# Turning the level-one and level-two signature features once a tile instead of twice

## The chip, the cores and the metric

The kernel runs on one core of a Trainium2 chip. The metric is the device time of one execution in microseconds (us), the median of several runs. A core has TensorE (PE in the rows; PEld is its weight load), VectorE (DVE), ScalarE (ACT), GpSimd (POOL) and SyncE (SP), which here only issues DMAs.

## The reference

The input is 64 sequences of 64 time steps with 7 channels. The model is one audio block in three parts: a path signature of depth 4 with a linear map on top, an attention layer that works through lambda maps, and a mixture of eight experts. Only the signature is touched here:

```
x  = concat([time, inp])                      # C = 8 channels
dx = x[:, 1:] - x[:, :-1]                     # 63 steps
levels 1..4 are running sums of outer products: 8, 64, 512 and 4096 numbers per token
sig = concat(level1, level2, level3, level4)
h   = sig @ W.T + b                           # 128 outputs per token
```

There are 64 x 63 = 4032 tokens.

## The kernel before, in words

**Tiles.** Two sequences, 126 tokens, make a tile; the signature stage runs over 32 tiles. A tile has its tokens on the partitions. Levels 2 and 3 are made there by outer products on VectorE and GpSimd and by prefix sums that TensorE takes with a triangular matrix. Level 4 is never formed: the 512 features of level 3 (tile `A3`), 64 of level 2 and 8 of level 1 (tile `A2X`) are turned so that features lie on the partitions, multiplied with weights for 8 channels at a time, and VectorE adds the 8 results of 128 columns into `Z`, each scaled by one channel of the step (`combine`, lines 549 to 560; rows of L554 and L556). A last prefix sum over tokens gives h (L711, read by VectorE in L587).

**Two halves of every number.** TensorE multiplies rounded fp32r numbers, so each operand is held as a rounded high part and a low part (value minus high part). A product is high*high + high*low + low*high. ScalarE makes the high parts by a copy that rounds (`Ah`, `AT`, `INCh`, `W1h`), VectorE or GpSimd the low parts by a subtraction (`Al`, `INCl`, `W1l`, and the low rows inside `AT`).

**The small features.** For levels 1 and 2 the parts share one pair of matmuls per half. ScalarE lays the features of a tile out in `AXs` (`tails`, L413), TensorE turns `AXs` into the PSUM area `psB` (`turn_rows`, L663 and L664), ScalarE copies `psB` to `AT` (`high_rows`, L428) and VectorE overwrites some rows of `AT` with the low part (`low_rows`, L518). `AT[:, u, 0]` holds level 2 high on partitions 0 to 63 and level 2 low on 64 to 127; `AT[:, u, 1]` holds level 2 high again (for the low weights), level 1 with the constant 1 twice, and level 1 low on partitions 96 to 103. `WT` holds the weights that belong to these rows.

**Turns and halves.** TensorE's own order in a step k is: half 0 of tile k (14 matmuls of 512 columns, L687), L711 for tile k-1, the turns of tile k+1 (four of `A3`, L660, then `AXs`), L719 for q, k and v of tile k-2, half 1 of tile k (14 more), the level-3 prefix sum of tile k+2 (L653, L654), and three turns for tiles k-2 and k-1 (L729, L730, L734). The order is written out by hand; each engine runs its own instructions in order and waits on semaphores. Steps 0 to 11 and 30 to 34 are unrolled, 12 to 29 run in loops.

**Side work.** In 16 of the steps the expert weights are split too: ScalarE copies 512 columns to `W1h` (L470) right after `XT` (L461), which waits for TensorE's L734, and GpSimd then subtracts (`W1l`, L377). GpSimd also makes `TOP` (L334), `INCl` (L343) and `HB` (L366). VectorE makes the level-3 increments `INC` from two tiles in SBUF (L503).

**Semaphores at the change.** `at_done` counts the turns of `AXs`, `ah_ready` ScalarE's copies of a tile (before: `Ah` and `AT`, two a tile), `al_ready` VectorE's three subtractions. TensorE starts half 0 when `ah_ready` is complete for the tile and its ninth matmul when `al_ready` is.

Of the kernel before, what the change touches and what calls it, by code (L numbers as in the profile page):

```python
# [7 lines left out]
f32 = mybir.dt.float32  # L8
# [3 lines left out]
ALU = mybir.AluOpType  # L12
ACT = mybir.ActivationFunctionType
# [3 lines left out]
C = 8  # L17
NT, TOK = 32, 126
# [3 lines left out]
C3, C2 = C ** 3, C ** 2  # L22
TAIL = C2 + C + 1
# [133 lines left out]
def signatures(nc, m):  # L157

    K, ident_t, before, upto_now, PV, eps, carrier = (m[n] for n in "K ident_t before upto_now PV eps carrier".split())
# [6 lines left out]
    with ExitStack() as ctx:  # L166
        def sb(name, shape, dt=f32):
            return ctx.enter_context(nc.sbuf_tensor(name, shape, dt))
# [8 lines left out]
        A2X = sb("A2X", [TOK, NT, TAIL])  # L177
        INC, A3, TOP = sb("INC", [TOK, C3]), sb("A3", [TOK, C3]), sb("TOP", [TOK, 2, C3])
        INCh, INCl, BFh = sb("INCh", [TOK, C3], f32r), sb("INCl", [TOK, C3], f32r), sb("BFh", [TOK, TOK], f32r)
        AXs = sb("AXs", [TOK, 2, C2 + 128])  # L180
        Ah, Al = (sb(n, [128, 2, NCH, TOK], f32r) for n in ("Ah", "Al"))
        AT = sb("AT", [128, 2, 2, TOK], f32r)
        WR = sb("WR", [128, 2, 2, 512])
# [20 lines left out]
        psS3 = PS[0][0:TOK, :]  # L204
        psT = PS[1][:, 0:NCH * TOK].rearrange("p (c s) -> p c s", c=NCH)
        psU = [PS[2 + h][0:TOK, :].rearrange("p (d o) -> p d o", d=4) for h in range(2)]
        psB = PS[4][:, 0:2 * TOK].rearrange("p (c s) -> p c s", c=2)
        psQT, psVT = PS[5][:, 0:TOK], PS[5][0:DK, 128:128 + TOK]
        psH = PS[6][0:TOK, 0:F]
        psX, psQKV = PS[7][:, 0:TOK], PS[7][0:TOK, 128:128 + QKV]  # L210
# [192 lines left out]
        @block.scalar  # L403
        def _(act):
            def high(c, to):
                act.wait_ge(wsig_in[c], 16)
                act.activation(to, raw[c], ACT.Copy).then_inc(w_hi, 1)

            def tails(t, u):
                wait_from_one(act, at_done, t - 1)  # L410
                for lo, hi, to, n in ((0, C2, 0, 2), (C2, TAIL, 2 * C2, 2), (C2, C2 + C, C2 + 96, 1)):
                    part = A2X[:, bass.ds(t, 1), lo:hi]
                    act.activation(AXs[:, u, to:to + n * (hi - lo)].rearrange("p (n c) -> p n c", n=n),  # L413
                                   part.broadcast_to([TOK, n, hi - lo]), ACT.Copy).then_inc(ax_ready, 1)
                wait_from_one(act, z_ready, t - 1)
                act.activation(Vt[:, u], tile(V, t), ACT.Copy).then_inc(vt_ready, 1)

            def inc_high(t):
                act.wait_ge(inc_ready, t + 1)
                wait_from_one(act, s3_done, t)  # L420
                act.activation(INCh[:], INC[:], ACT.Copy).then_inc(inch_ready, 1)  # L421

            def high_rows(t, u):
                act.wait_ge(tt_done, t + 1)
                wait_from_one(act, u1_done, t - 1)
                act.activation(Ah[:, u], psT, ACT.Copy).then_inc(ah_ready, 1)
                act.wait_ge(at_done, t + 1)
                act.activation(AT[:, u], psB, ACT.Copy).then_inc(ah_ready, 1)  # L428

            act.wait_ge(const_in, 16)  # L430
            act.activation(BFh[:], before, ACT.Copy).then_inc(first_copies, 1)
            act.wait_ge(c_ready, 1)
            act.activation(A2X[:, :, C2:C2 + C], C2h[:], ACT.Copy).then_inc(first_copies, 1)
            high(0, Wh[:, 0])
            inc_high(0)
            high(1, Wh[:, 1])
            act.wait_ge(consts_set, 3)
            act.wait_ge(first_copies, 2)
            act.wait_ge(a2_ready, 1)
            tails(0, 0)  # L440
            inc_high(1)
            for c in (2, 3):
                high(c, Wh[:, c])
            high_rows(0, 0)
            for c in range(2):
                high(NCH + c, WT[:, c])

            def step(k, u):
                w = 1 - u
                if on(k + 1, 0, NT):  # L450
                    tails(k + 1, w)
                if on(k + 2, 0, NT):
                    inc_high(k + 2)
                if on(k + 1, 0, NT):
                    high_rows(k + 1, w)
                if on(k - 1, 0, NT):
                    act.wait_ge(mv_ready, k)
                    act.activation(SD[:, w, 0:1], MV[:, w, 1:2], ACT.Sqrt, bias=eps[0:TOK, :]).then_inc(sd_ready, 1)
                    act.wait_ge(xt_done, k)
                    wait_from_one(act, qkv_done, k - 2)  # L460
                    act.activation(XT[:, w], psX, ACT.Copy).then_inc(xt_ready, 1)  # L461

            def shared_high():
                act.wait_ge(early_in, 16 * 5)
                act.activation(S1h[:], SR1, ACT.Copy).then_inc(s_split, 1)

            def w1_high(j, u):

                act.wait_ge(w1_in[u], (j - OPENED) * 16 + 16)
                act.activation(W1h[:, bass.ds(j - OPENED, 1), I * u:I * u + I].rearrange("p e i -> p (e i)"), WRW[:, u],  # L470
                               ACT.Copy).then_inc(w1_hi, 1)
            run_steps(act, step, after={1: shared_high, 6: lambda: act.wait_ge(a2_ready, 4), 11: lambda: act.wait_ge(a2_ready, 8)},
                      extra=w1_high, first=OPENED)
            act.wait_ge(bn_ready, 1)
            act.activation(bnt[0:DK, 1:2], mvv[:, 1:2], ACT.Sqrt, bias=eps[0:DK]).then_inc(sdv_ready, 1)
            act.wait_ge(bn_ready, 2)
            act.activation(bnt[:, 0:1], mvq[:, 1:2], ACT.Sqrt, bias=eps[:]).then_inc(sdv_ready, 1)

        @block.vector
        def _(dve):  # L480
# [30 lines left out]
                dve.tensor_tensor(A3[:], psS3, TOP[:, u], ALU.add).then_inc(a3_ready, 1)  # L511

            def low_rows(t, u):
                dve.wait_ge(ah_ready, 2 * t + 1)
                dve.tensor_tensor(Al[:, u], psT, Ah[:, u].bitcast(f32), ALU.subtract).then_inc(al_ready, 1)
                dve.wait_ge(ah_ready, 2 * t + 2)
                for lo, hi, c in ((64, 128, 0), (96, 96 + C, 1)):
                    dve.tensor_tensor(AT[lo:hi, u, c], psB[lo:hi, c], AT[lo:hi, u, c].bitcast(f32), ALU.subtract).then_inc(al_ready, 1)  # L518

            def weight_low(c):  # L520
                dve.wait_ge(w_hi, c + 1)
# [119 lines left out]
        def _(pe):  # L641
# [14 lines left out]
            def turn_rows(t, u):  # L656
                pe.wait_ge(a3_ready, t + 1)
                wait_from_one(pe, al_ready, 3 * t)
                for c in range(NCH):
                    ins = pe.transpose(psT[:, c], A3[:, 128 * c:128 * c + 128], ident_t)  # L660
                ins.then_inc(tt_done, 1)
                pe.wait_ge(ax_ready, 3 * t + 3)
                pe.transpose(psB[:, 0], AXs[:, u, 0:128], ident_t)  # L663
                pe.transpose(psB[:, 1], AXs[:, u, C2:C2 + 128], ident_t).then_inc(at_done, 1)  # L664

            def half(k, u, h, done):

# [30 lines left out]
            def step(k, u):  # L698
                w = 1 - u
                if on(k, 0, NT):  # L700
                    pe.wait_ge(ah_ready, 2 * (k + 1))
                    wait_from_one(pe, c0_done, k)
                    half(k, u, 0, u0_done)
                drain(k, 0)
# [950 lines left out]
```

## Time and profile before

| | |
|---|---|
| runs shown, median (lowest, highest) | 601.2 us (599.21, 615.41), 3 runs |
| profiled execution, its own time | 604.21 us |
| its span | 602.4 us |
| granted clock of TensorE, mean | 0.985 |
| busy: PE, DVE, ACT, POOL | 571.7, 453.1, 254.0, 250.0 us |

The profiled execution takes 1.8 us beside its span, and is 3.0 us above the median of the runs. "Busy" of an engine counts the time in which at least one of its instructions is under way; TensorE's matmuls overlap, so the distance between the starts of two neighbours, not their length, is what one of them takes. The signature stage is the stretch from the start to about 300 us; the attention part and the experts follow.

### The profile page before, as it was taken

The numbers are of one execution on the slowest core, as the hardware profiler recorded it, in microseconds if no ns is written. First come the engines' busy times: TensorE is split into PE (matmuls) and PEld (weight loads), VectorE is DVE, ScalarE is ACT, GpSimd is POOL, SyncE is SP. The second block draws the span as 40 slices with busy tenths as digits, with TensorE's granted clock in tenths as the row PEclk, the third lists the DMA queues.
The fourth block names the chain that finished last, engine by engine and source line by source line (L and its number), as shares of the span: only waits on it lengthen the run. The fifth ranks groups of instructions, "written<-read, shape, count | busy, mean of one in ns | idle before, by whom it ended". The sixth has DMA issues, their size and how long they took to land. (4 is left out here: it accounts for less than half of the span.)

```text
span 602.4 us, 14214 instructions
## 1 busy us (share of the span) xinstructions
PE 571.7 (95%) x4404; PEld 475.0 (79%) x4404; DVE 453.1 (75%) x1248; ACT 254.0 (42%) x626; POOL 250.0 (41%) x268
## 2 busy tenths in 40 slices
PE   2999999999999999999999999999999899999993
PEld 0678887888888888888666788888888788888882
DVE  6789989879999999997675688888898364444441
ACT  3433232323333333332033565665655545555541
POOL 3634332325545554461024256555563233333332
PEclk9999999999999999999999899999999799999997
DMA  8504455366655665545655544444320413222200
GB/s 299 53 2 138 132 179 179 103 204 213 196 175 172 204 213 180 174 149 173 190 120 138 144 109 119 119 100 102 91 59 19 116 58 86 74 65 67 66 32 1
DMA packets 108758, 75.50 MB, mean 125 GB/s; under 512 B 48112, under 2 KB 103063, under 8 KB 108704
## 3 DMA queue, kind: packets, MB, share of 16 engines
q1 hardware_dynamic: 103212, 68.00, 39.9%
q0 software_dynamic: 3296, 6.27, 3.3%
q10 hardware_dynamic: 2196, 0.53, 0.5%
q8 instruction: 32, 0.52, 0.4%
q14 instruction: 22, 0.18, 0.1%
HBM read 25.99 MB, written 49.33 MB: 125 GB/s over the span
## 5 line engine op out<-in xcount | busy, mean ns | idle before, releaser
L556 DVE SCALAR_TENSOR_TENSOR Z<-PSC,Vt,Z 126x128 f32<-126x128 f32 x224 | 78.6, 351 | 8.7 <-PE PSC L687 0.9
L1240 DVE SCALAR_TENSOR_TENSOR P<-PSC,QN 128x1024 f32<-128x1024 f32 x64 | 75.2, 1216 | 12.1 <-PE PSC L1410 9.0
L687 PE MATMUL PSC<-Wh,Ah 128*126 128x512 f32 x256 | 77.6, 425 | 0.2 <-ACT AT L428 0.2
L687 PE MATMUL PSC<-Wl,Ah 128*126 128x512 f32 x256 | 70.0, 395 | 0.7 <-DVE Wl L522 0.7
L687 PE MATMUL PSC<-Wh,Al 128*126 128x512 f32 x256 | 70.2, 396 | 0.0
L343 POOL TENSOR_TENSOR INCl<-INC,INCh 126x512 fp32r<-126x512 f32 x31 | 39.8, 1283 | 72.1 <-ACT INCh L421 72.1
L790 POOL DMA_INDIRECT out_h<-LC,KVH x39 | 37.9, 971 | 70.4 <-DVE LC L829 67.4
L847 PE MATMUL PSC<-W1h,IM 128*128 x156 | 59.6, 423 | 0.3 <-issue 0.2
L687 PEld LDWEIGHTS PSC<-Wl,Ah 128*126 128x126 f32 x256 | 47.6, 186 | 12.9 <-issue 1.1
L687 PEld LDWEIGHTS PSC<-Wh,Al 128*126 128x126 f32 x256 | 48.1, 188 | 12.1
L461 ACT ACTIVATE XT<-PS 128x126 f32<-128x126 f32 x32 | 8.9, 278 | 106.9 <-PE PS L734 106.9
L687 PEld LDWEIGHTS PSC<-Wh,Ah 128*126 128x126 f32 x256 | 44.4, 189 | 8.3 <-issue 1.4
L822 DVE TENSOR_TENSOR P<-PSC,P 128x512 f32<-128x512 f32 x39 | 26.9, 691 | 28.3 <-PE PSC L847 28.3
L377 POOL TENSOR_TENSOR W1l<-WRW,W1h 128x512 f32 x16 | 20.8, 1299 | 65.0 <-ACT W1h L470 65.0
L334 POOL TENSOR_TENSOR TOP<-A2T,Vhalf 126x512 f32<-126x512 f32 (+1 forms) x32 | 43.0, 1344 | 2.7 <-DVE A2T L499 2.7
L421 ACT ACTIVATE INCh<-INC 126x512 fp32r<-126x512 f32 x32 | 20.2, 632 | 52.6 <-DVE INC L503 52.6
L867 PE MATMUL PS<-W,P 128*128 x312 | 41.2, 275 | 0.0
L687 PE MATMUL PSC<-WT,AT 128*126 128x512 f32 (+1 forms) x128 | 40.4, 396 | 0.0
L1065 POOL DMA_INDIRECT routed<-R,POS x32 | 32.3, 1008 | 17.5 <-DVE CB L1259 6.6
L1440 PE MATMUL PS<-S,GF 128*126 128x128 f32 x256 | 38.6, 286 | 0.0
L503 DVE TENSOR_TENSOR INC<-A2X,V 126x512 f32 (+1 forms) x32 | 38.3, 1198 | 0.1
L867 PEld LDWEIGHTS PS<-W,P 128*128 128x128 f32 x312 | 37.9, 192 | 0.1
(226 smaller groups left out, 1315.1 us busy)
## 6 DMA issues: line engine op xcount, KB each, us to landing
routed<-nobody SPq DMA_DIRECT2D x30, 1170.0 KB, 5.4
KVH<-routed SPq DMA_DIRECT2D x39, 130.0 KB, 2.1
IM<-v_pad SPq DMA_DIRECT2D x124, 36.0 KB
WRW<-in_w SPq DMA_DIRECT2D x16, 256.0 KB, 3.2
R<-h_rows SPq DMA_DIRECT2D x16, 129.9 KB
W1l<-in_wsig SPq DMA_DIRECT2D x4, 512.0 KB, 7.9
W<-in_w SPq DMA_DIRECT2D x8, 256.0 KB, 3.4
q_raw<-QS SPq DMA_DIRECT2D x32, 63.0 KB
```

The source lines that it names most:

```text
L334: pool.tensor_tensor(TOP[:, u].rearrange("p (a b) -> p a b", b=C), A2T[:, bass.ds(t, 1)].rearrange("p t a b -> p (t a b)").unsqueeze(2).br ...
L343: pool.tensor_tensor(INCl[:], INC[:], INCh[:].bitcast(f32), ALU.subtract).then_inc(incl_ready, 1)
L503: dve.tensor_tensor(INC[:].rearrange("p (a b) -> p a b", b=C), A2X[:, bass.ds(t, 1), 0:C2].rearrange("p t c -> p (t c)").unsqueeze(2).broa ...
L556: ins = dve.scalar_tensor_tensor(Z[:, u], psU[h][:, d], sc, Z[:, u], ALU.mult, ALU.add)
L687: ins = pe.matmul(out, a, w, start=(n == 0), stop=(n == len(turn) - 1))
L790: pool.indirect_dma_start(out_rows, bass.IndirectOffsetOnAxis(XS[:, k % XB, IDC:IDC + 1].bitcast(i32), 0), OS[:, k % 2], None, bounds_chec ...
L822: dve.tensor_tensor(GX[:, n % 2], psU[n % 2][1], SG[:, n % 2], ALU.mult).then_inc(gx_ready, 1)
L847: ins = pe.matmul(psU[n % 2][h], a[:, n % 2], b[:, bass.ds(e, 1), I * h:I * h + I].rearrange("p e i -> p (e i)"), start=(p == 0), stop=(p ...
L867: ins = pe.matmul(psY[n % 2], GT[:, n % 2, i], W2[:, bass.ds(Tensor.expert[n], 1), i].rearrange("p e f -> p (e f)"), start=(i == 0), stop= ...
L1065: pool.indirect_dma_start(routed, bass.IndirectOffsetOnAxis(POS[:, 2 * g + t:2 * g + t + 1], 0), R[:, g % RB, t], None).then_inc(scattered ...
L1240: dve.scalar_tensor_tensor(P[:, b], psC[u], 0.0, QN[:, g % 2, b:b + 1].broadcast_to([128, DK, SP]), ALU.max, ALU.mult).then_inc(p_ready, 1)
L1440: ins = pe.matmul(psF[:, t], GF[:, i, TOK * t:TOK * t + TOK], S2[:, i], start=(i == 0), stop=(i == IC - 1))
```

## The change

Before, `AXs` was 192 columns wide per tile, with level 2 written twice side by side, and it was turned in two overlapping windows of 128 columns, into two areas of `psB`. Now it is 128 columns wide, level 2 stands in it once, and one turn fills one area `psB` of 126 columns. ScalarE's one copy of 252 columns becomes two copies of 126: 64 partitions into `AT[:, u, 0]` and all 128 into `AT[:, u, 1]`. VectorE's subtraction for level 2 low reads partitions 0 to 63 and writes partitions 64 to 127; before, it read and wrote 64 to 127. `ah_ready` counts three copies a tile.

```diff
-        AXs = sb("AXs", [TOK, 2, C2 + 128])
+        AXs = sb("AXs", [TOK, 2, 128])
...
-        psB = PS[4][:, 0:2 * TOK].rearrange("p (c s) -> p c s", c=2)
+        psB = PS[4][:, 0:TOK]
...
-                for lo, hi, to, n in ((0, C2, 0, 2), (C2, TAIL, 2 * C2, 2), (C2, C2 + C, C2 + 96, 1)):
+                for lo, hi, to, n in ((0, C2, 0, 1), (C2, TAIL, C2, 2), (C2, C2 + C, 96, 1)):
...
                 act.wait_ge(at_done, t + 1)
-                act.activation(AT[:, u], psB, ACT.Copy).then_inc(ah_ready, 1)
+                act.activation(AT[0:C2, u, 0], psB[0:C2], ACT.Copy).then_inc(ah_ready, 1)
+                act.activation(AT[:, u, 1], psB, ACT.Copy).then_inc(ah_ready, 1)
...
-                dve.wait_ge(ah_ready, 2 * t + 1)
+                dve.wait_ge(ah_ready, 3 * t + 1)
                 dve.tensor_tensor(Al[:, u], psT, Ah[:, u].bitcast(f32), ALU.subtract).then_inc(al_ready, 1)
-                dve.wait_ge(ah_ready, 2 * t + 2)
-                for lo, hi, c in ((64, 128, 0), (96, 96 + C, 1)):
-                    dve.tensor_tensor(AT[lo:hi, u, c], psB[lo:hi, c], AT[lo:hi, u, c].bitcast(f32), ALU.subtract).then_inc(al_ready, 1)
+                dve.wait_ge(ah_ready, 3 * t + 3)
+                dve.tensor_tensor(AT[C2:2 * C2, u, 0], psB[0:C2], AT[0:C2, u, 0].bitcast(f32), ALU.subtract).then_inc(al_ready, 1)
+                dve.tensor_tensor(AT[96:96 + C, u, 1], psB[96:96 + C], AT[96:96 + C, u, 1].bitcast(f32), ALU.subtract).then_inc(al_ready, 1)
...
                 pe.wait_ge(ax_ready, 3 * t + 3)
-                pe.transpose(psB[:, 0], AXs[:, u, 0:128], ident_t)
-                pe.transpose(psB[:, 1], AXs[:, u, C2:C2 + 128], ident_t).then_inc(at_done, 1)
+                pe.transpose(psB, AXs[:, u], ident_t).then_inc(at_done, 1)
...
-                    pe.wait_ge(ah_ready, 2 * (k + 1))
+                    pe.wait_ge(ah_ready, 3 * (k + 1))
```

TensorE's order between half 0 and half 1 of a step, before (`A` is `A3`, `PSC` and `PS` are PSUM):

```order
L687 MATMUL PSC<-WT,AT 126x512 x2
L711 MATMUL PS<-Z,K 126x128
L660 MATMUL PSC<-K,A 128x126 x4
L663 MATMUL PS<-K,AXs 128x126
L664 MATMUL PS<-K,AXs 128x126
L719 MATMUL PS<-wqkv_s,XT 126x160
```

and now:

```order
L687 MATMUL PSC<-WT,AT 126x512 x2
L711 MATMUL PS<-Z,K 126x128
L661 MATMUL PSC<-K,A 128x126 x4
L664 MATMUL PS<-K,AXs 128x126
L719 MATMUL PS<-wqkv_s,XT 126x160
```

One turn of 126 columns is gone from every tile; nothing else of TensorE moved.

ScalarE's order around its copies of a turned tile, before:

```order
L426 ACTIVATE Ah<-PSC 128x504 [waits u1_done,tt_done]
L428 ACTIVATE AT<-PS 128x252 [waits at_done]
L458 ACTIVATE SD<-MV,eps 126x1 [waits mv_ready]
L461 ACTIVATE XT<-PS 128x126 [waits xt_done]
L413 ACTIVATE AXs<-A2X 126x128 [waits at_done]
```

and now:

```order
L426 ACTIVATE Ah<-PSC 128x504 [waits u1_done,tt_done]
L428 ACTIVATE AT<-PS 64x126 [waits at_done]
L429 ACTIVATE AT<-PS 128x126
L459 ACTIVATE SD<-MV,eps 126x1 [waits mv_ready]
L462 ACTIVATE XT<-PS 128x126 [waits xt_done]
L413 ACTIVATE AXs<-A2X 126x64 [waits at_done]
```

One copy became two, and the first of the three copies into `AXs` has half the columns. The rest stands as it stood.

## Rows read from the trace of the kernel before

**Rows 1.** The page: span, then busy time and instructions of each engine.

```profile
span 602.4 us, 14214 instructions
PE 571.7 (95%) x4404; PEld 475.0 (79%) x4404; DVE 453.1 (75%) x1248; ACT 254.0 (42%) x626; POOL 250.0 (41%) x268
```

**Rows 2.** TensorE's waits from 20 to 300 us: us in total, times, longest.

```profile
PE PSC L687 <- DVE Wl L522: 0.7, 1, 0.7
PE PS L734 <- DVE XN L610: 0.3, 1, 0.3
PE PS L729 <- DVE QS L605: 0.2, 1, 0.2
```

**Rows 3.** Timeline of TensorE, one tile: start us, us, instructions.

```profile
156.05 0.38 PE L711 MATMUL PS<-Z,K 126*126 126x128 f32 x2
156.27 0.59 PE L660 MATMUL PSC<-K,A 126*128 126x126 f32 x4
156.70 0.27 PE L663 MATMUL PS<-K,AXs 126*128 126x126 f32 x1
156.81 0.27 PE L664 MATMUL PS<-K,AXs 126*128 126x126 f32 x1
156.92 0.44 PE L719 MATMUL PS<-wqkv_s,XT 128*126 128x160 f32 x2
...
164.49 0.38 PE L711 MATMUL PS<-Z,K 126*126 126x128 f32 x2
```

**Rows 4.** Weight load of the removed turn, from the tile view: min, median, max ns.

```profile
L663 PEld LDWEIGHTS PS<-K,AXs x32: 140/142/231, 16.1 to 283.2; 126*128 126x128 f32 x32
```

**Rows 5.** Timeline of VectorE in a tile without the weight split.

```profile
120.48 0.68 DVE L503 TENSOR_TENSOR INC<-A2X,V 126x512 f32<-126x512 f32 x1
...
122.70 0.29 DVE L587 TENSOR_TENSOR H<-PS,tokb 126x128 f32<-126x128 f32 x1 [1.14 <-PE PS L711]
```

**Rows 6.** Timeline of VectorE in a tile with the weight split.

```profile
151.59 0.62 DVE L518 TENSOR_TENSOR AT<-PS,AT 64x126 fp32r<-64x126 f32 x2
152.24 1.51 DVE L556 SCALAR_TENSOR_TENSOR Z<-PSC,Vt,Z 126x128 f32<-126x128 f32 x4
...
154.26 1.69 DVE L503 TENSOR_TENSOR INC<-A2X,V 126x512 f32 x1
...
156.47 0.29 DVE L587 TENSOR_TENSOR H<-PS,tokb 126x128 f32<-126x128 f32 x1
...
158.87 0.15 DVE L608 RECIPROCAL SD<-SD 126x1 f32<-126x1 f32 x1
```

**Rows 7.** Timelines of ScalarE and GpSimd in the same tile.

```profile
153.08 0.28 ACT L461 ACTIVATE XT<-PS 128x126 f32<-128x126 f32 x1 [3.58 <-PE PS L734]
153.27 0.63 ACT L470 ACTIVATE W1h<-WRW 128x512 f32 x1
...
157.39 0.38 ACT L428 ACTIVATE AT<-PS 128x252 fp32r<-128x252 f32 x1
157.65 0.30 ACT L458 ACTIVATE SD<-MV,eps 126x1 f32<-126x1 f32 x1
...
154.10 1.30 POOL L377 TENSOR_TENSOR W1l<-WRW,W1h 128x512 f32 x1 [4.04 <-ACT W1h L470]
```

**Rows 8.** Groups of VectorE, whole span: busy us, mean ns, idle before.

```profile
L1240 DVE SCALAR_TENSOR_TENSOR P<-PSC,QN 128x1024 f32<-128x1024 f32 x64 | 75.2, 1216 | 12.1 <-PE PSC L1410 9.0 <-POOL QN L1084 3.0
...
L518 DVE TENSOR_TENSOR AT<-PS,AT 64x126 fp32r<-64x126 f32 x64 | 18.8, 294 | 2.0
```

**Rows 9.** Timelines of TensorE and ScalarE at the first tile.

```profile
18.18 2.04 PE L687 MATMUL PSC<-Wh,Ah 128*126 128x512 f32 x4 [0.15 <-ACT AT L428]
...
24.67 1.18 PE L687 MATMUL PSC<-Wl,Ah 128*126 128x512 f32 x4 [0.68 <-DVE Wl L522]
```

**Rows 10.** Stretches: length, busy of PE, PEld, DVE, ACT, POOL, granted clock, DMA share, GB/s.

```profile
469.00:472.00 3.00, 0.73 (x4) 0.50 (x5) 0.82 (x4) 2.67 (x7) 0.21 (x1) 0.90 0.52 128
472.00:475.00 3.00, 3.00 (x15) 2.98 (x15) 0.90 (x3) 0.57 (x3) 0.50 (x1) 0.50 0.50 128
```

## The prediction

> **What bounds the kernel now.** I read the page first, for the engines' shares: TensorE is busy for 571.7 of 602.4 us and VectorE for 453.1, which names a suspect and no more [rows 1]. Then the waits of TensorE over the signature stage, where all edits lie: between 20 and 300 us it stood still three times, 1.2 us together, and 0.7 of that is one wait for the weights' low parts in the opening [rows 2]. Then the timelines of one tile, engine by engine. TensorE starts L711 at 156.05 and again at 164.49, so a tile takes 8.44 us, and in between its instructions follow one another without a gap [rows 3]. VectorE in a tile without the weight split is idle for 1.14 us before it reads h, waiting for L711 [rows 5]. In a tile with the split that idle time is nearly gone: the increments, L503, take 1.69 us instead of 0.68 [rows 5, 6], while GpSimd's subtraction L377 runs from 154.10 to 155.40 [rows 7]. Yet such a tile takes the same 8.44 us [rows 3]. So TensorE sets the pace in every tile from the opening to the end of the stage, VectorE follows it with 1.0 us to spare that is either idle or spent inside L503, and a us off TensorE's own sequence is a us off the stage.
>
> **The turn that goes.** L663, L664 and L719 start at 156.70, 156.81 and 156.92 [rows 3], so one turn holds TensorE for (156.92 - 156.70) / 2 = 0.11 us; the four turns of L660, from 156.27 to 156.70, give 0.43 / 4 = 0.107. I take 0.107. Both bounds come from rows: the lower is 0.10, what rounding to hundredths leaves of that distance; the upper is the weight load of such a turn, 0.142 us [rows 4], which goes too and would be the price if loads and not columns set the pace in that row of six turns. The columns are the nearer row, since the start-to-start distance is what is being asked. There are 32 turns less. The first lies in the opening, where TensorE later waits 0.68 us for VectorE's weight subtraction [rows 9], which no turn delays: it is worth nothing. The other 31 lie where TensorE does not wait: 31 x 0.107 = 3.3 us, with bounds 31 x 0.10 = 3.1 and 31 x 0.142 = 4.4.
>
> The Trainium skill prices this differently ("TensorE: Matmul & The Clock Gate", section "Back-to-back issue gap"): some 81 ns for a matmul of 128 columns in a stream of weight loads and matmuls. By it, as an estimate, the sum would be 31 x 0.081 = 2.5 us. The rows above have 0.107 for the very instruction, and the measurement decides.
>
> **ScalarE.** One copy of 252 columns, which holds the engine from 157.39 to 157.65, 0.26 us, becomes two of 126. A PSUM copy of 126 columns holds it from 153.08 to 153.27, 0.19 us [rows 7], so two take 0.38: 0.12 us more a tile. Behind them waits L458, the square root. It ended at 157.95 and VectorE read it at 158.87 [rows 6, 7]: 0.92 us of cover, 0.8 left. The first copy into `AXs` loses 64 columns and becomes a little shorter. ScalarE was busy for 254 of 602 us [rows 1]. Price 0; without the cover it would be 31 x 0.12 = 3.7 us. At the first tile TensorE's half 0 waits for exactly this copy (0.15 us, [rows 9]) and will start some 0.1 us later; the wait of 0.68 us at 24.67 stands behind it and swallows that. What is late next if it did not: nothing for 0.5 us.
>
> **VectorE.** As many instructions as before, with the same shapes. One of them now reads partitions 0 to 63 and writes 64 to 127. No row of before shows such a shift. Below, it costs what the same subtraction costs in place, 0.29 us [rows 8]; a gain is excluded, since shape and types are the same. Above, I bound it by VectorE's longest group on PSUM, 1.22 us [rows 8], which would be 0.93 more. I take 0.29, the row of the same shape. Even the upper end fits: the idle 1.14 less the 0.107 that TensorE no longer gives leaves 1.03 us in a plain tile, and in a split tile the 1.01 us that L503 spends behind GpSimd plus the small gap before L587 are as much.
>
> **Why the split tiles follow too.** There VectorE seems full, with 0.13 us or so free. But the chain that ends in L587 starts on TensorE: L734, then XT, W1h, W1l, and L503 ends 0.55 us after W1l, at 155.95 [rows 6, 7]. All of it lies before the removed turn, which stands between L711 and the next L734, so this chain moves with TensorE. The stretch from L587 to `combine` (156.47 to 152.24 + 8.44 = 160.68, L518 ends just before it) is VectorE's own 4.2 us with no wait [rows 6]. It will end 0.107 us late against TensorE, L503 then starts at 0.27 instead of 0.16 us after W1l, and its time behind GpSimd shrinks by as much. TensorE needs `Z` for L711 at 156.05 and has it at 153.75 [rows 3, 6], 2.3 us early.
>
> **Sum.** -3.3 us on TensorE, 0 elsewhere: the profiled execution of 604.2 would take 600.9. That execution is 3.0 us above the median of 601.2, and the same difference from the median gives 597.9 us, 0.55% less. A change within 2%, 12 us, is about what a measurement of this kernel can't tell from none.
>
> **Rivals.**
> 1. VectorE becomes the bound in the 16 split tiles. For it: only some 0.13 us are idle there. Against: the time inside L503 is a wait, as the 0.68 us of the plain tile show. If it holds, those tiles keep 8.44 us and the gain is 15 x 0.107 = 1.6: 599.6 us. The Trainium skill ("SBUF — State Buffer", section "Who interferes with whom") says that a VectorE instruction with two SBUF inputs and a GpSimd one that reads SBUF exclude each other for the whole instruction, and that who issues first wins. The trace agrees: L503 starts 0.16 us after W1l and ends 0.55 after its end.
> 2. Slower: the shifted write is dear. One mechanism, on VectorE at L518, e us more a tile. It is hidden up to e = 1.03, then TensorE waits for `Z` once its 2.3 us of reserve are used. The time is 597.9 + 31 x (e - 1.03) - 2.3: the gain is gone at e = 1.21, and 2% more (613.2) takes e = 1.60, an instruction of 1.9 us. Against it: the longest PSUM group has 1.22 us with 8 times the columns. For it: only that the shift was never shown.
> 3. The clock. TensorE's granted clock was 0.50, the level of 1.2 GHz, from 472 to 475 us, after three us in which the engine was busy for only 0.73 [rows 10]. Over the whole span the granted clock is 0.985 in the mean (the table of the times), so 602.4 x 0.015 = 9 us of clock are missing in this execution, and which gaps are followed by the lower level may differ once all comes 3.3 us earlier. Another stretch like this costs 3 x 0.50 = 1.5 us; two of them nearly take the gain back, 600.9, and two fewer give 594.9.
> 4. The change doesn't take the turn away in the loops. The instruction order speaks against it: each tile has one turn of `AXs`. Time 601.2.
>
> **How the numbers follow.** Forecast 0.78; rival 1 0.08; rival 2 0.03; rival 3 0.10, half to each side; rival 4 0.01. The likeliest is 597.9. Its bounds are 601.2 - 4.4 = 596.8 and 601.2 - 3.1 = 598.1. The runs themselves scatter: the fastest is 2.0 below the median, the profiled one 3.0 above. So the range is 596.8 - 2.0 = 594.8 to 598.1 + 3.0 = 601.1, and I take 594.8 to 601.8 to hold rivals 1 and 3 too. Faster by over 2% (under 589) would need more clock back than rival 3 has, 0.02; slower by over 2% is rival 2 at its dear end, 0.02; within 2%, 0.96.
>
> **What would show it.** In the profile after: 32 fewer matmuls on TensorE; 8.33 us from one L711 to the next in plain and split tiles; the idle time before VectorE's reading of h 1.03 us in plain tiles and still about 0.13 in split ones; L503 at about 1.6 us there; L518 with two instructions of 0.29 us; no new wait of TensorE between 25 and 290 us; the stage 3.3 us shorter and everything after 306 us shifted by that. It is wrong if TensorE waits for `Z`, `AT` or `Ah`, if a tile still takes 8.44 us, or if the part after the stage changes its length by more than the stage does.

## The result, and the profile after

| | before | after |
|---|---|---|
| runs, median (lowest, highest) | 604.46 us (599.21, 615.41), 22 runs | 600.76 us (596.40, 607.88), 22 runs |
| profiled execution, its own time | 604.21 us | 603.59 us |
| its span | 602.4 us | 601.8 us |
| granted clock of TensorE, mean | 0.985 | 0.983 |

The medians are 3.7 us apart. The ratio after to before, taken without the slow run of each kernel (615.41 and 607.88), is 0.995, with a 95% interval of 0.9927 to 0.9973: 3.0 us less, between 1.6 and 4.4. That is within 2%. The three runs of before that the prediction had (599.21, 601.2 and 615.41) belong to the 22.

The page of after, span and busy times, for [rows 1]; and its row of the granted clock in 40 slices of 15 us:

```profile
span 601.8 us, 14164 instructions
PE 570.4 (95%) x4372; PEld 472.3 (78%) x4372; DVE 452.7 (75%) x1248; ACT 253.4 (42%) x658; POOL 250.4 (42%) x268
...
PEclk9999999999999999999999699999999999999997
```

There are 32 matmuls less and 32 ScalarE instructions more. Before, the clock row was this, with two dips where after has one, at another place:

```profile
PEclk9999999999999999999999899999999799999997
```

TensorE's timeline of the tile of [rows 3] (start us, us, instructions):

```profile
155.11 0.38 PE L711 MATMUL PS<-Z,K 126*126 126x128 f32 x2
155.33 0.59 PE L661 MATMUL PSC<-K,A 126*128 126x126 f32 x4
155.75 0.27 PE L664 MATMUL PS<-K,AXs 126*128 126x126 f32 x1
155.86 0.44 PE L719 MATMUL PS<-wqkv_s,XT 128*126 128x160 f32 x2
...
163.47 0.38 PE L711 MATMUL PS<-Z,K 126*126 126x128 f32 x2
```

One turn is gone, and the next L711 follows after 8.36 us, where it was 8.44. Over tiles 10 to 29 the mean distance is 8.3505 us against 8.4432, 0.093 us a tile. From the first L711 of the stage to the last it is 258.06 us against 260.74: the stage is 2.7 us shorter. TensorE's waits between 20 and 300 us, for [rows 2] (us in total, times, longest):

```profile
PE PSC L687 <- DVE Wl L523: 0.5, 1, 0.5
PE PS L729 <- DVE QS L606: 0.4, 2, 0.2
PE PS L734 <- DVE XN L611: 0.3, 1, 0.3
```

No wait for `Z`, `AT` or `Ah` has come; the two small ones of L729 and L734 lie behind 290 us, where before has them too. VectorE's timelines, first of a plain tile for [rows 5], then of a tile with the weight split for [rows 6], with GpSimd's subtraction in it:

```profile
120.02 0.68 DVE L504 TENSOR_TENSOR INC<-A2X,V 126x512 f32<-126x512 f32 x1
...
122.13 0.29 DVE L588 TENSOR_TENSOR H<-PS,tokb 126x128 f32<-126x128 f32 x1 [1.03 <-PE PS L711]
...
153.15 1.29 POOL L377 TENSOR_TENSOR W1l<-WRW,W1h 128x512 f32 x1 [3.97 <-ACT W1h L471]
153.42 1.58 DVE L504 TENSOR_TENSOR INC<-A2X,V 126x512 f32 x1
155.53 0.29 DVE L588 TENSOR_TENSOR H<-PS,tokb 126x128 f32<-126x128 f32 x1
```

The idle time ahead of h fell from 1.14 to 1.03 us in the plain tile. In the split tile the increments (now L504) start 0.27 us after GpSimd's `W1l`, where it was 0.16, and take 1.58 us, where it was 1.69. VectorE lost 0.11 us there and got it back out of the time it spent behind GpSimd. The new subtractions, by instruction (duration ns min/median/max, first and last start us):

```profile
L518 DVE TENSOR_TENSOR AT<-PS,AT x32: 281/282/285, 18.9 to 284.4; 64x126 fp32r<-64x126 f32 x32
L519 DVE TENSOR_TENSOR AT<-PS,AT x32: 294/296/297, 19.2 to 284.7; 8x126 fp32r<-8x126 f32 x32
```

The shifted write takes 282 ns. ScalarE's two copies and the root behind them:

```profile
156.44 0.26 ACT L428 ACTIVATE AT<-PS 64x126 fp32r<-64x126 f32 x1
156.60 0.26 ACT L429 ACTIVATE AT<-PS 128x126 fp32r<-128x126 f32 x1
156.75 0.29 ACT L459 ACTIVATE SD<-MV,eps 126x1 f32<-126x1 f32 x1
```

The copies hold the engine from 156.44 to 156.75, 0.31 us, against 0.26 before [rows 7]: the second starts 0.16 us after the first.

So the stage is 2.7 us shorter, but the span of the profiled execution only 0.6. After the last L711 it runs for 308.0 us, and before it was 306.2; the rest, 0.2 us, lies ahead of the first L711. The stretches after TensorE's pause at 327 us (length; busy of PE, PEld, DVE, ACT, POOL; granted clock, DMA share, GB/s):

```profile
327.00:330.00 3.00, 2.84 (x24) 2.11 (x28) 1.62 (x9) 2.41 (x5) 0.00 (x0) 0.78 0.69 236
330.00:333.00 3.00, 3.00 (x35) 2.24 (x28) 2.56 (x4) 0.96 (x2) 0.00 (x0) 0.50 0.59 184
...
339.00:342.00 3.00, 3.00 (x16) 3.00 (x15) 0.14 (x1) 1.18 (x2) 0.00 (x0) 0.50 0.28 68
342.00:345.00 3.00, 3.00 (x50) 2.51 (x52) 2.27 (x10) 2.95 (x4) 0.00 (x0) 0.94 0.00 0
```

TensorE is busy again behind the pause and has 1.2 GHz, the 0.50, for some 13 us. Before, its clock fell at this place too, but for a shorter time:

```profile
330.00:333.00 3.00, 3.00 (x47) 2.38 (x46) 2.52 (x10) 2.42 (x5) 0.00 (x0) 0.74 0.74 240
333.00:336.00 3.00, 2.73 (x16) 1.70 (x9) 1.61 (x2) 0.68 (x3) 0.10 (x1) 0.69 0.59 174
```

It fell again at 471 to 478 us [rows 10], where after has 1.00. From such stretches the time at the lower level is 13.7 us in after, and 3.4 + 6.8 = 10.2 us in before (an estimate that takes each stretch as a mix of 0.50 and 1.00). At half the clock that is (13.7 - 10.2) / 2 = 1.7 us more, beside the 1.8 measured behind the stage. Two questions were left: what each part of the edit is worth, and how much of a run's time is such clock.

### The profile page after: what moved, and what is told of

Its sections match the earlier page's. It is cut to its first block and busy times, and to the rows that moved or that the text cites. A ratio compares the mean times of both kernels' runs of the same rounds, so it can differ in the third digit from the quotient of the medians.

```text
span 601.8 us, 14164 instructions
## 1 busy us (share of the span) xinstructions
PE 570.4 (95%) x4372; PEld 472.3 (78%) x4372; DVE 452.7 (75%) x1248; ACT 253.4 (42%) x658; POOL 250.4 (42%) x268
## 5 line engine op out<-in xcount | busy, mean ns | idle before, releaser
L687 PE MATMUL PSC<-Wh,Ah 128*126 128x512 f32 x256 | 78.1, 427 | 0.2 <-ACT AT L429 0.2
L687 PE MATMUL PSC<-Wl,Ah 128*126 128x512 f32 x256 | 70.2, 395 | 0.5 <-DVE Wl L523 0.5
L687 PE MATMUL PSC<-Wh,Al 128*126 128x512 f32 x256 | 70.3, 396 | 0.0
L687 PEld LDWEIGHTS PSC<-Wl,Ah 128*126 128x126 f32 x256 | 47.7, 187 | 12.9 <-issue 0.9
L687 PEld LDWEIGHTS PSC<-Wh,Al 128*126 128x126 f32 x256 | 48.2, 188 | 12.1
L687 PEld LDWEIGHTS PSC<-Wh,Ah 128*126 128x126 f32 x256 | 44.5, 189 | 8.6 <-issue 1.4
L687 PE MATMUL PSC<-WT,AT 128*126 128x512 f32 (+1 forms) x128 | 40.3, 395 | 0.0
L504 DVE TENSOR_TENSOR INC<-A2X,V 126x512 f32 (+1 forms) x32 | 36.7, 1147 | 0.1
```

What stands on the lines that cost most here:

```text
L504: dve.tensor_tensor(INC[:].rearrange("p (a b) -> p a b", b=C), A2X[:, bass.ds(t, 1), 0:C2].rearrange("p t c -> p (t c)").unsqueeze(2).broa ...
L687: ins = pe.matmul(out, a, w, start=(n == 0), stop=(n == len(turn) - 1))
```

## The experiments

Each is written as a change of the kernel before or after. "Tile" is the mean distance between L711s over tiles 10 to 29, "stage" that from the first to the last L711. Most of the kernels ran once, with the profiler, so their whole times are read only beside their clocks.

### What a turn is worth

**Turns put back.** `psB2` is an unused area beside `psB`; n is 1 in `second_turn`, 2 in `three_turns`, 3 in `four_turns`, 4 in `five_turns`.

```diff
                 pe.wait_ge(ax_ready, 3 * t + 3)
+                for _ in range(n):
+                    pe.transpose(psB2, AXs[:, u], ident_t)
                 pe.transpose(psB, AXs[:, u], ident_t).then_inc(at_done, 1)
```

`second_turn`: 

> The changed kernel with a second turn of AXs put back on TensorE, into the unused half of the bank; ScalarE and VectorE as in the change. If the turn alone made the gain (theory), a tile goes back from 8.35 to 8.44 us, 0.09 us more a turn, and the distance from the first L711 to the last grows by some 2.7 us over the changed kernel's 258.1 us. If the gain came from elsewhere (rival: the shorter copies into AXs), the tile stays at 8.35 us.

`five_turns`: 

> The changed kernel with four more turns of AXs into the unused half of the bank. The start-to-start distance says 0.107 us a turn, the two tile lengths 0.093. By the first a tile takes 8.35 + 4 x 0.107 = 8.78 us, by the second 8.35 + 4 x 0.093 = 8.72. A price of the weight load, 0.142, would give 8.92.

**The turn taken away altogether.** In `no_turn` only the first tile's small features are turned; all later tiles use the first tile's numbers of levels 1 and 2, so that part of the computation is left out.

```diff
-                pe.transpose(psB, AXs[:, u], ident_t).then_inc(at_done, 1)
+                if isinstance(t, int) and t == 0:
+                    pe.transpose(psB, AXs[:, u], ident_t).then_inc(at_done, 1)
+                else:
+                    pe.nop().then_inc(at_done, 1)
```

> The changed kernel without the turn of AXs from the second tile on; the bank keeps the first tile's turn, so the small features of all later tiles are those of the first. One turn a tile has 8.35 us, two 8.443, five 8.777: from two to five each turn costs 0.111, from one to two 0.093. Theory: a turn costs 0.107 and an odd number of matmuls between two L711 adds 0.014 on average, seen as alternating tiles of 8.34 and 8.36; then with no turn (even) a tile takes 8.443 - 2 x 0.107 = 8.23 us and the alternation is gone. Rival: VectorE begins to bind at 8.35 us, then the tiles stay between 8.31 and 8.35 us and TensorE shows waits for it.

Measured, with the number of turns of `AXs` in a tile:

| kernel | turns | tile us | step us | stage us | time us (clock) |
|---|---|---|---|---|---|
| `no_turn` | 0 | 8.2468 | | 255.06 | 598.44 (0.985) |
| after | 1 | 8.3505 | 0.104 | 258.06 | 603.59 (0.983) |
| `second_turn` | 2 | 8.4432 | 0.093 | 260.82 | 603.70 (0.987) |
| `three_turns` | 3 | 8.5937 | 0.150 | 265.10 | 605.55 (0.988) |
| `four_turns` | 4 | 8.7095 | 0.116 | 268.49 | 609.10 (0.988) |
| `five_turns` | 5 | 8.7774 | 0.068 | 270.49 | 610.87 (0.995) |

The second turn gives back the length of before to the last digit, 8.4432: the turn alone makes the tile's difference. The steps are uneven, 0.068 to 0.150, though the turns themselves start 0.107 to 0.11 us apart in each of these traces; their mean is (8.7774 - 8.2468) / 5 = 0.106. Five turns took 8.777 us, as 0.107 each said (8.78); the 8.92 of the weight load is out. What I had thought of first, that every other tile loses some hundredths because tiles take 8.34 and 8.36 us in turn in after, fell with `no_turn`: it would have had an even 8.229, and has 8.26 and 8.23 in turn. The middle of the series was then asked for by itself:

`three_turns`: 

> The changed kernel with two more turns of AXs into the unused half of the bank. Measured so far: no turn 8.247 us a tile, one 8.351, two 8.443, five 8.777. If the price is 0.111 each beyond two: 8.555. If two turns are the exception (every other number carries 0.015 more): 8.443 + 0.107 + 0.015 = 8.565, and tiles alternate by 0.02 to 0.03.

`four_turns`: 

> The changed kernel with three more turns. By 0.111 each beyond two: 8.666 us a tile. By 0.107 each and no extra for even numbers: 8.657 without alternation; with the extra: 8.672 with alternation.

What I expected for three and for four turns missed: 8.5937 is above both theories, and 8.7095 above all three. Which instructions beside the turns take the few hundredths (the 28 long matmuls L687, by their starts) changes from kernel to kernel, and why is open.

**Columns or the weight load?** The upper bound of the prediction was a weight load of 0.142 us. `narrow_turn` has the second turn with 8 loaded columns and 126 streamed ones.

```diff
+                pe.transpose(psB2, AXs[:, u, 96:104], ident_t)
                 pe.transpose(psB, AXs[:, u], ident_t).then_inc(at_done, 1)
```

> The changed kernel with a second turn of 8 of the 128 columns of AXs: 8 columns are loaded as weights, 126 are streamed as in the full turn. If the streamed columns are the price, a tile takes the 8.44 us of the full second turn; if the loaded ones are, it stays within 0.02 us of 8.35.

TensorE's timeline of a tile in `narrow_turn`, and the weight load of its narrow turn (ns min/median/max):

```profile
157.02 0.27 PE L664 MATMUL PS<-K,AXs 126*8 126x126 f32 x1
157.13 0.27 PE L665 MATMUL PS<-K,AXs 126*128 126x126 f32 x1
157.24 0.44 PE L720 MATMUL PS<-wqkv_s,XT 128*126 128x160 f32 x2
...
L664 PEld LDWEIGHTS PS<-K,AXs x32: 87/87/131, 16.4 to 283.5; 126*8 126x8 f32 x32
```

The turn that loads 8 columns holds its place for the same 0.11 us as the one that loads 128. The tile is 8.4405 us against 8.4432 with the full second turn. The load itself became shorter, 87 ns for 142, so the load isn't the price: it is hidden. That the streamed columns are, and not a fixed price of every turn, this run can't tell, as it streams 126 columns too. One row of after speaks for the columns. The first of the two L719, of 160 columns and float32 as well, lasts 0.30 us and both together 0.44, so the second starts 0.14 us behind the first; 0.107 x 160 / 126 would be 0.136:

```profile
155.86 0.30 PE L719 MATMUL PS<-wqkv_s,XT 128*126 128x160 f32 x1
```

### The other two parts, each alone in the kernel before

`shift_only` has the shifted write and nothing else, `two_copies` only the split copy of ScalarE (with its counts).

```diff
-                for lo, hi, c in ((64, 128, 0), (96, 96 + C, 1)):
-                    dve.tensor_tensor(AT[lo:hi, u, c], psB[lo:hi, c], AT[lo:hi, u, c].bitcast(f32), ALU.subtract).then_inc(al_ready, 1)
+                dve.tensor_tensor(AT[C2:2 * C2, u, 0], psB[0:C2, 0], AT[0:C2, u, 0].bitcast(f32), ALU.subtract).then_inc(al_ready, 1)
+                dve.tensor_tensor(AT[96:96 + C, u, 1], psB[96:96 + C, 1], AT[96:96 + C, u, 1].bitcast(f32), ALU.subtract).then_inc(al_ready, 1)
```

> The kernel before, with only VectorE's subtraction changed: it reads partitions 0 to 63 and writes 64 to 127. Theory: the instruction takes 0.29 us as in place, the tile stays at 8.44 us. Rival: the shift costs time on VectorE, then the instruction is longer than 0.30 us, and beyond 1.3 us the tile grows.

```diff
-                act.activation(AT[:, u], psB, ACT.Copy).then_inc(ah_ready, 1)
+                act.activation(AT[:, u, 0], psB[:, 0], ACT.Copy).then_inc(ah_ready, 1)
+                act.activation(AT[:, u, 1], psB[:, 1], ACT.Copy).then_inc(ah_ready, 1)
```

> The kernel before, with only ScalarE's copy of 252 columns split into two of 126 (both of 128 partitions). Theory: 0.1 us more on ScalarE a tile, all of it covered, tile 8.44 us. Rival: the later square root holds up VectorE's reciprocal and with it TensorE's last turn; then a tile takes up to 8.54 us.

Their subtraction and their copies, by instruction (first row `shift_only`):

```profile
L517 DVE TENSOR_TENSOR AT<-PS,AT x32: 281/283/284, 18.1 to 286.2; 64x126 fp32r<-64x126 f32 x32
```

```profile
L428 ACT ACTIVATE AT<-PS x32: 263/272/273, 17.0 to 283.3; 128x126 fp32r<-128x126 f32 x32
L429 ACT ACTIVATE AT<-PS x32: 273/284/285, 17.1 to 283.4; 128x126 fp32r<-128x126 f32 x32
```

Both keep the tile at 8.4432 us, as expected, so neither costs or brings anything that a tile shows. And yet they took 599.76 and 599.49 us, 5 us less than the 604.77 us of before beside them: both executions had a clock of 0.994. Here it first showed that whole times of single executions can't carry a difference of 3 us.

### How much VectorE has to spare

`dve_extra3` and `dve_extra5` put 3 and 5 more subtractions of the same shape ahead of the shifted one, into a scratch tile `SCR`.

```diff
+                for n in range(3):
+                    dve.tensor_tensor(SCR[C2:2 * C2, n], psB[0:C2], AT[0:C2, u, 0].bitcast(f32), ALU.subtract)
                 dve.tensor_tensor(AT[C2:2 * C2, u, 0], psB[0:C2], AT[0:C2, u, 0].bitcast(f32), ALU.subtract).then_inc(al_ready, 1)
```

> The changed kernel with three more subtractions like the shifted one a tile on VectorE, into a scratch tile. They take some 0.31 us each, 0.94 together. The prediction said up to 1.03 us more are hidden in plain and in split tiles alike: a tile stays at 8.35 us, the idle time before VectorE's reading of h falls to about 0.1 us. Rival (VectorE is the bound in the split tiles): split tiles grow to some 9.2 us.

> The same with five more, 1.57 us a tile. By the prediction's price line 1.57 - 1.03 = 0.54 us a tile come through once TensorE's 2.3 us of reserve are used: tiles of 8.35 us at first, of some 8.89 later, and TensorE shows waits for Z. If VectorE's time behind GpSimd in the split tiles does not shrink (rival), they take 9.9 us.

VectorE's timeline of a split tile in `dve_extra3`, then in `dve_extra5`:

```profile
154.72 0.68 DVE L520 TENSOR_TENSOR SCR<-PS,AT 64x126 fp32r<-64x126 f32 x3
155.32 0.27 DVE L521 TENSOR_TENSOR AT<-PS,AT 64x126 fp32r<-64x126 f32 x1
155.62 0.30 DVE L522 TENSOR_TENSOR AT<-PS,AT 8x126 fp32r<-8x126 f32 x1
```

```profile
150.22 1.07 DVE L520 TENSOR_TENSOR SCR<-PS,AT 64x126 fp32r<-64x126 f32 x5
151.21 0.27 DVE L521 TENSOR_TENSOR AT<-PS,AT 64x126 fp32r<-64x126 f32 x1
...
153.87 0.88 DVE L505 TENSOR_TENSOR INC<-A2X,V 126x512 f32 x1
...
155.07 0.26 DVE L591 TENSOR_TENSOR H<-PS,tokb 126x128 f32<-126x128 f32 x1
```

An extra one costs (155.32 - 154.72) / 3 = 0.20 us and neither its length of 0.27 nor the 0.31 that I had expected: the next starts before it ends. So the two kernels load VectorE with 0.60 and 0.99 us, less than the 0.94 and 1.57 that they were meant to. The Trainium skill ("VectorE: DVE Perf Modes", section "Two Vector instructions with no wait between them") says that one starts early only if its inputs and its output begin in the same groups of 32 partitions as the last ones did, and is held until the earlier ones are finished if not. The trace agrees: L522, which works at other partitions, starts 0.30 us after L521, whose 0.27 us are then over.

With three extras (0.60 us) the split tiles stay at 8.351 us, hidden as forecast. Plain tiles past the opening stay too, but with no idle time ahead of h (126.24 us), where 0.1 was expected of a larger load. With five (151.21 - 150.22 = 0.99 us) they take 8.385 us, 0.035 more, VectorE has no idle time ahead of h, and the increments' time behind GpSimd has shrunk from 1.58 to 0.88 us. So the reserve of a split tile is some 0.95 us. By the Trainium skill ("SBUF — State Buffer", section "Who interferes with whom") whoever issues first holds the port that both want. The trace agrees: the increments end 0.56 us after the GpSimd instruction that had started ahead of them. In after that is `W1l`, and in `dve_extra3` too, where they start 0.6 us later and take 0.98. In `dve_extra5` `W1l` is over at 153.17 and they start at 153.87, behind GpSimd's next one, which ends at 154.20:

```profile
153.13 1.07 POOL L335 TENSOR_TENSOR TOP<-A2T,Vhalf 126x512 f32 x1
```

But `dve_extra3` took 605.39 us (clock 0.985) and its stage 261.76 us, 3.7 longer than after. TensorE's waits between 20 and 300 us in `dve_extra3`:

```profile
PE PS L714 <- issue: 2.1, 3, 1.6
PE PS L732 <- DVE QS L609: 0.2, 1, 0.2
```

It is five of the first nine distances, around the steps in which VectorE also finishes the level-two sums of several tiles at once (L496, L500). They are 10.43, 9.93, 8.75, 9.70 and 8.76 us, where after has 8.73, 9.20, 8.38, 9.20 and 8.37: 3.7 us more, all that the stage gained. There the reserve is none or less than 0.6 us. The first of them grew by 1.7 us, more than the extras take. 1.1 us of that are one VectorE instruction with two inputs in SBUF (L247). In after it starts ahead of a GpSimd subtraction and takes 0.69 us; the extras push it to behind that one's start, and it takes 1.79:

```profile
41.76 1.79 DVE L247 TENSOR_TENSOR E<-C3h,Vhalf 126x512 f32<-126x512 f32 x1
41.72 1.29 POOL L373 TENSOR_TENSOR S1l<-W1l,S1h 128x512 fp32r<-128x512 f32 x1 [3.80 <-ACT S1h L467]
```

So 0.6 us more on VectorE can cost more than 0.6 us, when it changes which of the two engines starts first. `dve_extra5` took 610.9 us, with a stage of 265.93 us. Its plain tiles without those sums take 8.48 to 8.93 us, so there 0.99 us are too much as well.

### The clock

TensorE pauses for 0.9 us between 324 and 330 us (the place shifts with the kernel), where it waits for ScalarE's `YC`, and for 1.8 us near 470 us, where it waits for VectorE's `R` (L1520). `fill_early` puts four matmuls of 512 columns, whose result nobody reads, into the first pause; `after_filled` also fills the second, and `before_filled` is the same in the kernel before.

```diff
                 if k == 1:
                     spread(2)
+                    keep_busy(pe, 4, PS[4][:, :], S1h[:])
...
+                if g == NG - 1:
+                    keep_busy(pe, 7, PS[2][:, :], S1h[:])
                 if on(g, 0, NG):
                     pe.wait_ge(xn_ready, g + 1)
...
                 if g == NG - 1:
+                    keep_busy(pe, 3, PS[2][:, :], S1h[:])
                     on_pe.x_turn(pe, 0)
```

First in one execution, `after_filled_look`: 

> The changed kernel with matmuls on an unused bank in three places where TensorE stood: 4 after L1470 of step 1 (325 to 327 us), 7 and 3 around the turns of the last group (471 to 474 us). Theory: the granted clock falls after these gaps, so with them filled the mean clock is 0.99 or more and the time is the 596 to 597 us of the fastest runs. Rival: the clock falls for another reason; then it falls as often and the time is 600 us.

It took 595.88 us with a clock of 0.994. Then four kernels beside before on one chip, with several runs each:

`before_filled`: 

> The kernel before with the same three groups of 4, 7 and 3 filling matmuls. Theory: what spreads the times of both kernels from 596 to 606 us is the granted clock after TensorE's gaps at 325 and 470 us. Filled, this kernel takes 599 us nearly every time, with a mean clock of 0.99 or more, 4 to 5 us under the plain one's median of 604.5. Rival: the spread has another cause; then it remains.

`after_filled`: 

> The changed kernel with the fills: 596.2 us nearly every time. Its distance from before_filled is then the change's own effect without the clock: the tiles say 0.093 x 31 = 2.9 us. If the clock interacts with the change, the distance is another.

`fill_early`: 

> The changed kernel with the first fill alone (4 matmuls at 325 us). If each of the two places makes its own fall of the clock, this removes the falls at 330 us and leaves those at 472 us (each some 3 to 4 us): times of 596 and of 599 to 600 us, no profile with a low clock before 400 us.

`after_again`, the kernel after, unchanged: 

> The changed kernel as it is, on the same chip and beside the same runs of the kernel before. Times from 596 to 603 us, median 600.5, and 3 us below the kernel before in the median; the ratio 0.995.

| kernel | median (lowest, highest), runs | ratio to before, interval |
|---|---|---|
| before | 604.3 (599.31, 607.52), 23 | |
| `after_again` | 601.6 (599.0, 603.24), 12 | 0.9958, 0.9934 to 0.9981 |
| `before_filled` | 600.45 (599.22, 607.04), 12 | 0.995, 0.9924 to 0.9977 |
| `after_filled` | 598.18 (597.77, 598.33), 4 | 0.9899, 0.9867 to 0.9931 |
| `fill_early` | 597.89 (597.77, 598.84), 4 | 0.9896, 0.9864 to 0.9927 |

TensorE's timeline in `fill_early` at the first pause, and the clock behind it:

```profile
323.86 1.01 PE L1470 MATMUL PS<-KVH,K 16*128 16x448 f32 x2
324.81 1.20 PE L104 MATMUL PS<-S1h 128*128 128x512 f32 x4
325.84 0.65 PE L1492 MATMUL PS<-WO,YC 128*126 128x128 f32 x4
...
327.00:330.00 3.00, 3.00 (x49) 2.19 (x49) 2.56 (x10) 2.01 (x5) 0.00 (x0) 1.00 0.73 233
```

In after and in `after_again`, one and the same program, the matmuls for `YC` stood behind a wait at the same place; `top` is a VectorE instruction further on. First after:

```profile
327.16 0.70 PE L1491 MATMUL PS<-WO,YC 128*126 128x128 f32 x4 [0.91 <-ACT YC L1144]
...
348.47 0.19 DVE L1252 TENSOR_REDUCE top<-eq 126x4 f32<-126x32 f32 x1
```

and `after_again`:

```profile
326.90 0.70 PE L1491 MATMUL PS<-WO,YC 128*126 128x128 f32 x4 [0.91 <-ACT YC L1144]
...
327.00:330.00 3.00, 3.00 (x52) 2.43 (x52) 1.88 (x10) 2.43 (x4) 0.00 (x0) 1.00 0.70 238
...
342.43 0.19 DVE L1252 TENSOR_REDUCE top<-eq 126x4 f32<-126x32 f32 x1
...
471.00:474.00 3.00, 3.00 (x13) 2.71 (x12) 0.17 (x1) 0.32 (x1) 1.99 (x2) 0.50 0.55 157
```

Behind the same pause of 0.91 us the clock fell in after and not in `after_again`, and the same work took 348.47 - 327.16 = 21.3 us in the one and 342.43 - 326.90 = 15.5 in the other. So this fall of the clock cost 5.8 us. In before, with its shorter fall, the same stretch took 17.1 us.

In `fill_early` the pause is closed and the granted clock stays at 1.00; the same stretch takes 15.5 us. As `after_again` shows, one profile without a fall says nothing of the fill; the clocks of many runs do. Of the 23 unfilled runs of before on this chip, 18 have a clock of 0.987 or less, and of the twelve of `before_filled` one (607.04 us, 0.984). All twelve of `after_again` have 0.989 or less, and the four of `after_filled` 0.992 to 0.994. So filling both pauses keeps the clock up nearly every time. With the first alone filled the four clocks are 0.989 to 0.995, and the profiled execution, 598.84 us, has the fall behind the second pause, as expected:

```profile
471.00:474.00 3.00, 3.00 (x16) 2.98 (x14) 0.00 (x0) 0.77 (x2) 0.82 (x1) 0.50 0.66 184
```

Eleven of the twelve runs of `before_filled` lie between 599.22 and 601.44 us, with clocks of 0.993 to 0.995. The 23 runs of before on the same chip fall into groups by clock: five at 0.993 or more with a median of 600.1 us, twelve at 0.985 to 0.987 with 604.2, six at 0.982 or 0.983 from 604.7 to 607.5. After does the same in its 22 runs: five at 0.994 with a median of 596.6, nine at 0.985 to 0.992 from 598.0 to 601.7, seven at 0.982 or 0.983 from 601.6 to 603.6, and one at 0.971 with 607.88. So whether the clock falls behind these two pauses is worth 4 to 6 us to one and the same kernel, more than the change.

At equal clock and on this one chip the two kernels can be set side by side. With 0.985 to 0.987, twelve runs of before have a median of 604.2 us and the five of `after_again` 601.5: 2.7 us. With 0.982 or 0.983 it is 605.3 and 602.3: 3.0 us. Filled it is 600.45 - 598.18 = 2.3 us. The 2.7 us that the stage became shorter lie in the middle. The groups at 0.993 and more, 600.1 and 596.6, are 3.5 us apart, but those runs aren't known to be from one chip, and `after_again` has none so high.

Two of the expectations were too low by more than a us: `after_filled` took 598.2 us and not 596.2, `before_filled` 600.45 and not 599. The same filled kernel had taken 595.88 in `after_filled_look`, with the same clock, 2.4 less than the profiled execution of `after_filled` (598.33). Of these, 1.7 us lie ahead of the first L711, which starts at 34.23 us there and at 35.95 here. So the opening is a second thing that moves whole times, and why is open.

`fill_early` took 1.04% less than before, and 0.6% less than after on the same chip (597.89 / 601.6). Four runs of it and four of `after_filled` don't tell the two apart, though the second fall still came in one of its executions.

## Why the prediction was right and wrong

The forecast was 597.9 us, in a range that goes to 601.8; the median is 600.76. Measured against the 604.46 that before really takes, 597.9 would have been a gain of 6.6 us, and 3.0 were measured. The mechanism was right: TensorE sets the pace, and a turn less is a tenth of a us less a tile.

- **The step that failed is the base.** "That execution is 3.0 us above the median of 601.2, and the same difference from the median gives 597.9 us": the sum made 604.2 into 600.9 and then took off 3.0 us that were not there. Two of the three runs behind 601.2, 599.21 and 601.2, lie where before's executions with a clock of 0.993 or more lie (599.3 to 601.8 us), and those were five of 23; the clocks of the three themselves are not on record. The median of 22 runs is 604.46, 0.25 us from the profiled execution. Without that last step the sum gives 600.9, and that it comes within 0.1 us of the measured 600.76 is partly luck, since the price of the turn in it was 0.4 to 0.6 us too big.
- **The turn's price was a little too big.** 31 x 0.107 = 3.3 us was forecast, in bounds of 3.1 to 4.4. The tile gave 0.093, 31 x 0.093 = 2.9, and the whole stage 2.7. The start-to-start distance of 0.107 was read rightly and still stands in every trace (and 0.106 is the mean of five steps), but single steps of the tile range from 0.068 to 0.150. A lower bound of 0.10 from rounding was too narrow, since rounding was not what moves it. The 0.081 us per matmul that the Trainium skill gives ("TensorE: Matmul & The Clock Gate", section "Back-to-back issue gap") would make 2.5 us, nearer to the stage's 2.7 than the forecast's 3.3. But the trace doesn't agree with its size: the turns start 0.107 to 0.11 us apart. The upper bound by the weight load fell with `narrow_turn`.
- **VectorE**: the shifted write costs what the one in place cost (282 against 294 ns), as forecast, and rival 2 is out. The idle time of 1.03 us in plain tiles came as forecast. In the split tiles the 0.11 us came out of the increments, 1.58 for the forecast 1.6, as the step said, and rival 1 is out. "1.0 us to spare" in every tile was too general: it holds to some 0.95 us in the split tiles, and not in five of the first nine distances, where 0.6 us more on VectorE already cost 3.7 us together. Rival 2, which counts on 1.03 us in all 31, priced a dear shift too low by as much.
- **ScalarE**: 0.05 us more a tile instead of 0.12, hidden either way (`two_copies`). The 0.19 us of a copy was read where ScalarE went on to another instruction; two copies in a row start 0.16 us apart.
- **"Everything after 306 us shifted by that"** missed. After the stage the profiled executions differ by 1.8 us the other way, and it is the clock: the low level at 329 to 342 us in after, and at 331 to 335 and 471 to 478 us in before, which by the estimate above is 1.7 of them. By the prediction's own last words, that the part after the stage should not change by more than the stage, this pair of profiles alone could not have shown the gain.
- **Rival 3** had the right mechanism and too small a size, and was used as a small scatter beside the sum. It was priced at 1.5 us a stretch of 3 us; the one fall behind the first pause in after cost 5.8, the groups are 4 to 6 us apart, and this decides which of 596 or 603 us a single run shows. It should have been asked of the base first: which clock had the three runs?
- **Rival 4** is out: 32 matmuls less. The waits came as forecast too, none new between 25 and 290 us.

Open: where the uneven hundredths of a step come from, what makes the opening 34.2 us in one execution and 36.0 in another, and why the same program's clock falls in one execution behind a pause of 0.9 us and not in the next.

## What to carry to other kernels

An instruction removed from the bound engine of a loop is worth its start-to-start distance times the trips, if each chain that passes through another engine has the reserve. Read that reserve in the special trips too, not only in the steady ones, and allow the loop's length some tenths of that distance of its own (here 0.093 for 0.107, and up to 0.150 in other steps). For a change of half a per cent, settle what the base is: group the runs by mean granted clock, and compare a loop's length within the trace ahead of whole times. A pause of TensorE of 0.9 us was followed by a lower clock that cost 5.8 us in one execution and by none in another of the same program, and filling the pauses brought as much as the instruction that was removed.

## What the runs showed of the hardware

- A VectorE subtraction of 64 partitions that reads PSUM at partition 0 and writes at 64 takes 282 ns (after). In place, before has 294 as the median of these and the 8-partition ones together, and the 8-partition ones alone take 296 in after.
- VectorE instructions of the same partitions with no wait between them start 0.20 us apart at a length of 0.27; with other partitions 0.30 (`dve_extra3`).
- A VectorE instruction with two inputs in SBUF that starts behind GpSimd's subtraction ends 0.54 to 0.56 us after it: 0.68 us become 1.58 (L504), 0.69 become 1.79 (L247).
- Two ScalarE copies of 126 columns from PSUM hold the engine for 0.31 us (after, `two_copies`), one of 252 columns for 0.26 (before).
- A float32 turn of 126 columns holds TensorE for 0.107 to 0.11 us whether it loads 128 columns or 8, and the loop it stands in changes by 0.068 to 0.150 us for one turn more or less.
- TensorE was at 1.2 GHz for some 13 us behind a pause of 0.91 us, though busy again all the time, and the work of 15.5 us took 21.3 (after). The same program had 2.4 GHz there in another execution (`after_again`), as had the filled ones.
